# Attention scores of three heads in four as three products of split halves

**Profile.** How to read it: one execution, slowest core, us unless ns; L and a number is a source line. 1 busy time by engine, 2 the same in 40 slices (tenths; PEclk the granted TensorE clock), 3 DMA queues, 4 the chain that set the end, 5 groups by cost and what they waited for, 6 DMA issues and landing times. The chain is left out here.

```text
span 2660.3 us, 52451 instructions
## 1 busy us (share of the span) xinstructions
PE 2557.5 (96%) x15138; PEld 2148.1 (81%) x15138; DVE 1308.5 (49%) x3664; ACT 1330.4 (50%) x3855; POOL 756.4 (28%) x724
## 2 busy tenths in 40 slices
PE   6999999999999899999999999999999989999998
PEld 4555887788777798899999999999999877777776
DVE  5434555555530455555565555655555546222321
ACT  2223666666642455565665656656556554322231
POOL 5401777677760122112212211211221110010101
PEclk9999999999999999999999999999999999999999
DMA  3211333333343688888888888888888865232230
GB/s 116 83 55 56 95 95 96 110 95 95 95 135 117 216 268 266 273 274 269 284 268 273 273 274 273 274 278 268 275 279 273 291 213 191 79 102 95 79 118 20
DMA packets 366637, 484.67 MB, mean 182 GB/s; under 512 B 35553, under 2 KB 274401, under 8 KB 363889
## 3 DMA queue, kind: packets, MB, share of 16 engines
q1 hardware_dynamic: 310768, 315.59, 38.0%
q0 software_dynamic: 37376, 134.76, 14.6%
q10 hardware_dynamic: 18432, 33.56, 3.4%
HBM read 391.50 MB, written 92.27 MB: 182 GB/s over the span
## 5 line engine op out<-in xcount | busy, mean ns | idle before, releaser
L1067 PE MATMUL psS<-kst,qst 128*128 128x288 f32 (+1 forms) x2048 | 556.6, 395 | 13.0 <-DMA qst<-qT_dram 10.7
L1100 PE MATMUL psO<-pT,vst 128*128 128x128 f32 x4096 | 540.7, 275 | 0.0
L1215 DVE TENSOR_SCALAR p_sb<-p_sb,rtot 128x512 f32<-128x512 f32 x512 | 264.5, 517 | 536.6 <-PE psS L1067 534.4
L1146 ACT ACTIVATE pT<-psTp 128x512 f32<-128x512 f32 x512 | 305.6, 597 | 402.2 <-PE psTp L1085 377.6
L1100 PEld LDWEIGHTS psO<-pT,vst 128*128 128x128 f32 x4096 | 497.5, 192 | 0.0
L1132 ACT ACTIVATE p_sb<-p_sb,negm 128x544 f32<-128x544 f32 x512 | 383.2, 748 | 101.4 <-DVE negm L1202 72.5
L1067 PEld LDWEIGHTS psS<-kst,qst 128*128 128x128 f32 x2048 | 351.9, 192 | 69.0 <-DMA qst<-qT_dram 7.8
L1202 DVE CUSTOM_DVE_ANT_0 p_sb<-psS,mask 128x544 f32<-128x544 f32 x512 | 366.2, 715 | 6.1 <-PE psS L1067 6.1
L48 PE MATMUL psP<-whi,xThi 128*128 128x512 f32 x768 | 315.5, 411 | 12.5 <-ACT stage L833 8.8
L1085 PE MATMUL psTp<-ident,p_sb 128*128 128x128 f32 x2048 | 307.1, 273 | 0.0
L50 PE MATMUL psP<-whi,xTlo 128*128 128x512 f32 x768 | 302.2, 394 | 0.0
(11 more groups left out here) (178 smaller groups left out, 3351.6 us busy)
## 6 DMA issues: line engine op xcount, KB each, us to landing
kst<-kT_dram SPq DMA_DIRECT2D x1024, 128.0 KB
qT_dram<-stage SPq DMA_DIRECT2D x128, 256.0 KB, 2.3
qst<-qT_dram SPq DMA_DIRECT2D x64, 512.0 KB
oT_dram<-oT ACTq DMA_DIRECT2D x128, 256.0 KB, 4.0
raw<-oT_dram SPq DMA_DIRECT2D x32, 1024.0 KB, 5.9
wraw<-wqkv_dram SPq DMA_DIRECT2D x12, 1024.0 KB, 5.1
kTn_dram<-stage SPq DMA_DIRECT2D x32, 256.0 KB, 2.3
vn_dram<-stage SPq DMA_DIRECT2D x32, 256.0 KB, 2.0
```

Source lines behind the costliest of these rows:

```text
L1067: mm = pe.matmul(psS[l % 2][:, cols].rearrange("p (k n) -> p k n", n=PSIZE), qst[i][:, h * ROWS:(h + 1) * ROWS], kst[i][:, some, h, :], st ...
L1100: mm = pe.matmul(out[:, l % G4, :], vst[i][:, c, h * HD:(h + 1) * HD], pT[l % 4][:, c * P:(c + 1) * P], start=(l % G4 == 0 and c == 0), st ...
L1146: nc.scalar.activation(pT[l % 4][:], psT[l % 2][:], ACT.Copy).then_inc(pT_ready, 1)
L1215: nc.vector.tensor_scalar(p_sb[:, h, 0:L], p_sb[:, h, 0:L], rtot[:, h:h + 1], None, ALU.mult)\
```

**Old kernel.**

| | before |
|---|---|
| time, median of 3 runs | 2664.57 us (2661.57 to 2671.44) |
| the profiled execution: time, span | 2662.13 us, 2660.3 us |
| TensorE busy | 2557.5 us, 96% |
| VectorE busy | 1308.5 us, 49% |
| ScalarE busy | 1330.4 us, 50% |
| GpSimd busy | 756.4 us, 28% |
| DMA, mean over the span | 182 GB/s |
| scores: matmul busy time, instructions | 556.6 us, x2048 |

**Task.**

```python
kc = k_cache[block_table].reshape(bsz, L, HK, D)      # L = 16 * 32
vc = v_cache[block_table].reshape(bsz, L, HK, D)
k_all = jnp.concatenate([kc, k], axis=1)              # 544 keys
v_all = jnp.concatenate([vc, v], axis=1)
...
scores = jnp.einsum('bqhd,bkhd->bhqk', q, k_all) * SCALE
scores = jnp.where(valid[:, None, None, :], scores, -1e+30)
probs = jax.nn.softmax(scores, axis=-1)
o = jnp.einsum('bhqk,bkhd->bqhd', probs, v_all)
```

**Change tried.** For key heads 1, 2, 3, 5, 6 and 7 of each sequence, ScalarE copies the keys of the head (544 columns) into a float32r tile `khi`, VectorE subtracts this from the keys into `klo`, and TensorE makes the scores from `qhi`, `qlo`, `khi` and `klo` with `split3`. `khi` and `klo` have three slots. The queries of three heads are split together, once for every four heads, in the step of the head that is not split (0 and 4); that head's scores stay as they were. ScalarE's copy is made seven heads ahead of the value product, VectorE's subtraction six heads ahead. The load of the next keys waits for the last subtraction and for the scores of head 4, in place of the scores of head 7. `high` and `low` are new.

```diff
--- before.py
+++ after.py
@@ -889,6 +889,8 @@
     CH = L // P
     QUADS = STEPS // G4
     W = L + S
+    PER = HK // 2 - 1
+    SLOTS = 3
     BANK = 512
     CUT = NPB // 2 * PSIZE
     FIRST = BANK + CUT - W
@@ -905,6 +907,10 @@
         kst = [t["kst0"], sb("kst1", [P, NPB, HK, PSIZE])]
         vst = [t["vst0"], sb("vst1", [P, CH, HK * HD])]
         qst = [sb(f"qst{i}", [P, HK * ROWS]) for i in range(2)]
+        khi = sb("khi", [P, SLOTS, W], F32R)
+        klo = sb("klo", [P, SLOTS, W], F32R)
+        qhi = [sb(f"qhi{i}", [P, 2, PER * ROWS], F32R) for i in range(2)]
+        qlo = [sb(f"qlo{i}", [P, 2, PER * ROWS], F32R) for i in range(2)]
         vnew = sb("vnew", [P, HK // G4, G4, HD])
         rows = [sb(f"rows{i}", [P, CH], I32) for i in range(2)]
         mask = [sb(f"mask{i}", [P, W]) for i in range(2)]
@@ -929,6 +935,8 @@
         zeroed = sem("a_zeroed")
         rows_ready = sem("a_rows_ready")
         mask_ready = sem("a_mask_ready")
+        high_ready = sem("a_high_ready")
+        low_ready = sem("a_low_ready")
         s_mm = sem("a_s_mm")
         s_ready = sem("a_s_ready")
         e_ready = sem("a_e_ready")
@@ -948,6 +956,19 @@
         def zero(x, n=1):
             return isinstance(x, int) and x < n
 
+        def split(l):
+
+            return l % G4 != 0
+
+        def slot(l):
+
+            return (l % NH - l % NH // G4 - 1) % SLOTS
+
+        def slot_used(l):
+
+            gone = [n for n in range(l - 1, l - NH, -1) if split(n)]
+            return gone[SLOTS - 1]
+
         def groups(eng, body):
 
             body(0, False)
@@ -959,7 +980,9 @@
         def _(sp):
             pages = [sp.alloc_register(f"page{k}") for k in range(NPP)]
             used = sp.alloc_register("used")
+            direct = sp.alloc_register("direct")
             sp.reg_mov(used, 0)
+            sp.reg_mov(direct, G4 + 1)
 
             def batch(g, j, early=False):
 
@@ -967,7 +990,9 @@
                 if not early:
                     sp.reg_add(used, used, NH)
                     sp.wait_ge(zeroed, 1)
-                    sp.wait_ge(s_mm, used)
+                    sp.wait_ge(s_mm, direct)
+                    sp.wait_ge(low_ready, used)
+                    sp.reg_add(direct, direct, NH)
                 if not zero(b):
 
                     sp.load(pages, d["table"].rearrange("(o n) -> o n", o=1)[:, bass.ds(b * NPP, NPP)])
@@ -1062,10 +1087,18 @@
                     turn = g * (BT // 2) + l // NH // 2 + 1
                     pe.wait_ge(q_in[i], 16 * turn)
                     pe.wait_ge(k_in[i], 16 * NPB * turn)
+                if split(l):
+                    pe.wait_ge(low_ready, m + 1)
                 for cols, some in ((slice(FIRST, BANK), slice(0, NPB - NPB // 2)),
                                    (slice(BANK, BANK + CUT), slice(NPB - NPB // 2, NPB))):
-                    mm = pe.matmul(psS[l % 2][:, cols].rearrange("p (k n) -> p k n", n=PSIZE),
-                                   qst[i][:, h * ROWS:(h + 1) * ROWS], kst[i][:, some, h, :], start=True, stop=True)
+                    if split(l):
+                        q, row = h // G4, slice((h % G4 - 1) * ROWS, h % G4 * ROWS)
+                        part = slice(some.start * PSIZE, some.stop * PSIZE)
+                        mm = split3(pe, psS[l % 2][:, cols], (qhi[i][:, q, row], qlo[i][:, q, row]),
+                                    (khi[:, slot(l), part], klo[:, slot(l), part]), True, True)
+                    else:
+                        mm = pe.matmul(psS[l % 2][:, cols].rearrange("p (k n) -> p k n", n=PSIZE),
+                                       qst[i][:, h * ROWS:(h + 1) * ROWS], kst[i][:, some, h, :], start=True, stop=True)
                 mm.then_inc(s_mm, 1)
 
             def transposes(g, l, last=False):
@@ -1125,6 +1158,25 @@
 
         @block.scalar
         def _(act):
+            def high(g, l):
+
+                m, i, h = g * STEPS + l, l // NH % 2, l % NH
+                turn = g * (BT // 2) + l // NH // 2 + 1
+                if split(l):
+                    if h == 1:
+                        act.wait_ge(k_in[i], 16 * NPB * turn)
+                    if not zero(m, NH // 2 + 1):
+                        act.wait_ge(s_mm, g * STEPS + slot_used(l) + 1)
+                    nc.scalar.activation(khi[:, slot(l), :].rearrange("p (k n) -> p k n", n=PSIZE), kst[i][:, :, h, :],
+                                         ACT.Copy).then_inc(high_ready, 1)
+                else:
+                    if h == 0:
+                        act.wait_ge(q_in[i], 16 * turn)
+                    if not zero(m, 2 * NH):
+                        act.wait_ge(s_mm, m + G4 - 2 * NH)
+                    nc.scalar.activation(qhi[i][:, h // G4, :], qst[i][:, (h + 1) * ROWS:(h + G4) * ROWS], ACT.Copy)\
+                        .then_inc(high_ready, 1)
+
             def exps(g, l):
 
                 m, h = g * STEPS + l, l % NH
@@ -1145,8 +1197,12 @@
                     act.wait_ge(pv_mm, m - 3)
                 nc.scalar.activation(pT[l % 4][:], psT[l % 2][:], ACT.Copy).then_inc(pT_ready, 1)
 
+            for l in range(AHEAD):
+                high(0, l)
             for l in range(AHEAD - 1):
                 exps(0, l)
+                if l < TURNED:
+                    high(0, l + AHEAD)
             for k in range(TURNED):
                 probs_out(0, k)
 
@@ -1162,6 +1218,8 @@
                     if l % G4 == 1 and not zero(g * STEPS + l, G4):
 
                         send(g, l // G4 - 1)
+                    if l + AHEAD + TURNED < STEPS or not last:
+                        high(g, l + AHEAD + TURNED)
 
             def send(g, q):
                 quad = g * QUADS + q
@@ -1186,6 +1244,18 @@
                     dve.wait_ge(s_ready, b * NH - NH)
                 nc.vector.tensor_scalar(mask[i][:, 0:L], t["key_no"][:],
                                         t["cached"][:, bass.ds(b, 1)], MASKED, ALU.is_ge, ALU.mult).then_inc(mask_ready, 1)
+
+            def low(g, l):
+
+                m, i, h = g * STEPS + l, l // NH % 2, l % NH
+                dve.wait_ge(high_ready, m + 1)
+                if split(l):
+                    nc.vector.tensor_tensor(klo[:, slot(l), :].rearrange("p (k n) -> p k n", n=PSIZE), kst[i][:, :, h, :],
+                                            khi[:, slot(l), :].rearrange("p (k n) -> p k n", n=PSIZE).bitcast(F32),
+                                            ALU.subtract).then_inc(low_ready, 1)
+                else:
+                    nc.vector.tensor_tensor(qlo[i][:, h // G4, :], qst[i][:, (h + 1) * ROWS:(h + G4) * ROWS],
+                                            qhi[i][:, h // G4, :].bitcast(F32), ALU.subtract).then_inc(low_ready, 1)
 
             def scores_done(g, l):
 
@@ -1233,15 +1303,19 @@
             nc.vector.memset(mask[1][:, L:W], 0.0).then_inc(mask_ready, 1)
             cached_keys(0, 0)
             for l in range(AHEAD):
+                low(0, l)
                 if l > 1:
                     norm(0, l - 2, True)
                 else:
                     scores_done(0, l)
                 least(0, l)
+            low(0, AHEAD)
 
             def group(g, last):
                 for l in range(STEPS):
                     ahead = l + AHEAD < STEPS or not last
+                    if l + AHEAD + 1 < STEPS or not last:
+                        low(g, l + AHEAD + 1)
                     if l + AHEAD - 2 < STEPS or not last:
                         norm(g, l + AHEAD - 2, ahead)
                     if ahead:
```

**Effect.** Slower: a run takes 1.2% more time than it did.

| | before | after |
|---|---|---|
| time, median of 4 runs | 2667.65 us (2661.57 to 2671.44) | 2696.57 us (2687.30 to 2707.88) |
| span of the profiled execution | 2660.3 us | 2692.1 us |
| attention, first score product to last value product | 1303.1 us | 1329.8 us |
| mean granted clock of TensorE | 0.990 | 0.977 |

The ratio is 1.0116, with a 95% interval of 1.0091 to 1.0141: the change made the kernel slower, by about 29 us between the medians. The forecast was 2617 us. The median of before holds one run more than the earlier one of 2664.57 us. The attention fills 884 to 2187 us of the span before, more than the 1000 to 2150 us given ahead of the prediction. Of the 31.8 us between the two spans 26.7 lie in the attention and 4.6 ahead of its first score product, at 884.0 us before and 888.6 us after.

The account below looks back on a forecast made before the run. The prediction took TensorE to bound the attention, at 2.516 us a head. From 2664.6 us it took off 59 for shorter score products and added 12 for stalls and loads: 2617 us, likely range 2592 to 2652.

Parts of the forecast that it names:

- a split head saves TensorE 0.15 us: Score products on TensorE: six float32r instructions take 0.77 us in place of 0.92, in six heads of eight, 59 us over 512.
- the copy and the subtraction would fit beside TensorE: Added work on ScalarE and VectorE: 2.15 and 2.18 us per head, 90% of the new step, both staying under TensorE.
- The feared path to slower: VectorE or ScalarE, with hidden semaphore latencies and issue time, needs 2.7 us per step: about 2757 us; chance of slower 0.12.
- about 10 us for stalls: Attention steps: every fourth is heavier on VectorE and ScalarE, with only two score buffers, so about 10 us are lost.
- A few us more: New-value loads in the attention, already close to their use, may cost a few us as DMA share rises to about 0.89.
- the forecast of 0.116 us per head: TensorE's saving averaged over all attention heads: 0.15 us in six of eight, 59 us over 512 heads.

**Why the prediction was wrong.**

The prediction was 2617 us, a gain of 47; the kernel takes 2696.57 us and is 29 us slower than before (2667.65 us).

**The main cause** is the fetching of VectorE's code. The added subtractions lengthened the body of its attention loop (one pass of it does 32 heads) from 253 to 286 instructions, and the code in front of it by 38. Each pass now fetches code again: the queue that brings it carries 94 packets of code in place of 29, five of them in every pass. After each branch back, and once more some 12 instructions later, VectorE waits with no releaser in the profile: 4.48 and 1.73 us in one pass, 22.1 and 14.0 us from 1200 to 2000 us under its two lines. Moving the untouched loop, by 48 writes of one column ahead of it, brought 2643.55 us and the 29 packets of before; the same 48 writes behind the loop left 2692.48 us and the 94 packets, 49 us more. Lengthening VectorE's loop to 286 instructions in the kernel before, with one-column writes and no split, cost it 42 us (2712.11 us against 2670.14), and moving that loop by 48 gave them back (2668.41 us against 2666.45). Of the measured time some 50 us are therefore this. That length and place of the loop decide is shown; that its body touches one piece of code more than can stay at hand is worked out from where the fetches stand.

**How 3 to 6 us of VectorE's wait in a pass reach the end.** TensorE runs out of scores to make within two heads of VectorE's stop: it idles 42.5 us from 1200 to 2000 us (800 less 757.5 busy), against 14.9 us with the loop moved (800 less 785.1). Behind most of these gaps its granted clock is 0.50, the 1.2 GHz level, for a few microseconds, some 40 us of the 800; the mean is 0.97, against 1.00. A pass takes 82.6 us in place of 78.2 with the loop moved. Over the 13 passes measured that is 57 us; the rest of the attention took 6 us less (255.4 against 261.8), so that 51 us are left in it. The free time of VectorE does not cover the wait: the kernel before with the long loop had VectorE 57% busy over these 800 us (456.9 us) and lost its 42 us all the same. A share of free time is spread over all steps, and the wait comes at once.

The Trainium skill, in "Runtime: NRT & Kernel Launch", section "Instruction fetch mechanics", says that a taken branch to code outside the window held in the engine's instruction memory forces a fetch before execution can go on. The traces agree, with 2.0 to 4.5 us of waiting ahead of the first instruction behind the branch, in the three runs whose loops were fetched again. That page of the Trainium skill gives blocks of 256 instructions, two of them held. Here the packets have 8192 bytes and come about 128 instructions apart (145 and 276 in one pass). That does not decide the block: if each block of 256 came as two such packets and the borders lay near 17 and 273 of the pass, the changed loop would touch three blocks, and the loop of before and both moved loops two, which fits every run here as well.

**The prediction that a split head saves TensorE 0.15 us was right, in part by luck.** It argued that six float32r products would hold TensorE for 0.77 us in place of 0.92. They hold it for 0.84 us, so this step saves 0.08 and not 0.15 us. But the float32 products ahead give way 0.09 us sooner (0.81 us for 0.90), which it had not foreseen, so that 0.17 us are saved. In a stretch of four heads without waits a head takes 2.378 us against 2.516, or 71 us over 512 heads where 59 were forecast.

**The prediction that the copy and the subtraction would fit beside TensorE was right.** It put them at 0.66 and 0.72 us; they take 0.647 and 0.721 us. With the loop moved, VectorE is busy 85% and ScalarE 79% of the time (forecast: 90%), and TensorE still runs at 98%. The feared path to slower, that the work itself becomes the bound at 2.7 us a head, did not come about: a head with the loop moved takes 800/327 = 2.446 us.

**The step that failed** is the term "about 10 us for stalls", taken off because every fourth step is heavier for VectorE and ScalarE and there are only two score buffers. It counted only engines waiting for each other's results, and asked what each added instruction lasts, never how many instructions the loop then has. The missing term, VectorE's wait for its code, is 49 us.

**"A few us more" for the new-value loads was mis-sized.** These loads bring the values of the 32 new keys. With the loop moved, issuing them a sequence earlier, into a second buffer, brought the ratio to the kernel before from 0.9898 to 0.9830 (2643.55 and 2624.16 us): some 18 us. They had been issued behind the 18 loads of keys and queries, and TensorE waited for them 2.0 us in 800 before the change and 12.8 us once the heads were shorter. With both causes away the time, 2624 us, lies 7 us above the forecast. That it comes so near is luck too: TensorE saves 12 us more than forecast where no one waits, and other parts, named below, gained less.

What stays open: the size of a piece of code and how many VectorE holds (of pieces of 128, three were enough and four were not), and why the parts of the attention outside the 13 measured passes gained nothing. With the loop moved the attention takes 1278.7 us in all and the 13 passes 1016.9; the rest, 261.8 us, was 255.8 us before. These parts hold 96 of the 512 heads, so the forecast of 0.116 us per head expected some 11 us less there. ScalarE's wait for the queries, 30.1 us in 800 with the loop moved, was still there when the new values came early, and nothing tested what it costs.

**What to carry to other kernels.**

Count the instructions of a loop body on each engine, waits and register operations included, before and after a change, and look at the instruction queues among the DMA queues: packets in a steady loop mean that code is fetched again in every pass. If idle time ends with "issue" right behind a branch, move the loop by a few dozen cheap instructions, and put the same instructions behind it in a second run; if the first alone is faster and its packets are gone, it is the code. When a bound engine gets faster, look again at every load that was just in time.

**What the runs showed that was not expected.**

- The place of a loop in the code, with every instruction of it the same, moved the time of the whole kernel by 49 us in 2692 (2643.55 and 2692.48 us), and in the kernel before by some 40 us (2668.41 and 2712.11 us, on two chips on which the kernel before took 2666.45 and 2670.14 us).
- The packet is the smaller part of a wait for code: after the branch at 1310.1 us the fetch of 8192 bytes starts at 1311.38 us and takes 0.33 us, and VectorE goes on at 1313.38 us. The DMA engines were 85% busy in these 100 us; whether the wait would be shorter with less traffic was not tested.
- A float32 product gives way sooner to a float32r one (0.81 us after the start of eight instructions) than to another float32 one (0.90 us).
- ScalarE's loop has 258 instructions in the changed kernel, 212 before. With VectorE's loop moved, q14 carried no packet from 1200 to 2000 us and q8 a single one, so ScalarE's longer loop was not fetched again at its place.
